# Pair rows gathered whole, stored to HBM and loaded back by quadrant

**Profile.** The page is one execution under the profiler, slowest core; times in us unless marked ns, Lnnn a source line. Parts: engine busy times, 40 slices in busy tenths (PEclk is TensorE's granted clock), DMA queues, the critical chain, the costliest instruction groups (busy, mean ns, idle before and its releaser), DMA issues.

```text
span 573.1 us, 6187 instructions
## 1 busy us (share of the span) xinstructions
PE 534.6 (93%) x2352; PEld 440.6 (77%) x2352; DVE 395.6 (69%) x364; ACT 235.7 (41%) x280; POOL 227.7 (40%) x183
## 2 busy tenths in 40 slices
PE   4899999699998929999999959999999999999998
PEld 4787788588887718878887848788888888888886
DVE  7468797489895547697957756788898553986531
ACT  3656765265662334433436334444124622121132
POOL 4710048731577788700005885443785060000000
PEclk8799999989999969999999979999999999999999
DMA  7861553045766456543446434243329697333000
GB/s 237 306 237 68 174 191 104 24 160 202 243 205 235 160 183 209 183 144 127 148 146 202 156 116 151 75 126 102 118 80 327 248 336 183 112 108 110 2 0 0
DMA packets 33117, 89.38 MB, mean 156 GB/s; under 512 B 11232, under 2 KB 11360, under 8 KB 33088
## 3 DMA queue, kind: packets, MB, share of 16 engines
q1 hardware_dynamic: 15984, 57.26, 29.8%
q0 software_dynamic: 14592, 23.12, 12.9%
q10 hardware_dynamic: 2512, 8.61, 3.9%
HBM read 107.81 MB, written 4.20 MB: 195 GB/s over the span
## 4 chain that ended last, share of the span: by engine, by line
PE 70%; DVE 9%; issue 7%; DMA 6%; ACT 4%; POOL 3%; POOLq 0%; ACTq 0%; DVEq 0%
PE gemm L1301 23%; PE gemm L1303 23%; PE gemm L1302 23%; DMA rows<-tables,pair_index 4%; ACT bop L564 3%; POOL rows L469 2%; DVE bop L961 2%; DVE w_lo L951 2%; PE gemm L1308 1%; DVE el_a L1017 1%; DMA not_rows<-tables,not_index 1%; ACT w_hi L558 1%; DMA el_a<-nt_rows,nt_index 1%; DVE el_b L1017 1%; DVE keep L947 1%
## 5 line engine op out<-in xcount | busy, mean ns | idle before, releaser
L1301 PE MATMUL gemm<-bop,w_hi 128*128 128x512 f32 x576 | 228.5, 397 | 26.9 <-DVE w_lo L951 14.9
L1302 PE MATMUL gemm<-bop,w_hi 128*128 128x512 f32 x576 | 226.3, 393 | 0.0
L1303 PE MATMUL gemm<-bop,w_lo 128*128 128x512 f32 x576 | 226.3, 393 | 0.0
L469 POOL DMA_INDIRECT rows<-tables,pair_index x96 | 125.0, 1302 | 167.9 <-DVE el_a L1017 138.3
L1301 PEld LDWEIGHTS gemm<-bop,w_hi 128*128 128x128 f32 x576 | 109.6, 190 | 53.8 <-DVE w_lo L951 18.7
L558 ACT ACTIVATE w_hi<-w_raw 128x1024 fp32r<-128x1024 f32 x77 | 81.1, 1058 | 162.9 <-PE gemm L1301 133.8
L951 DVE TENSOR_TENSOR w_lo<-w_raw,w_hi 128x1024 fp32r<-128x1024 f32 x77 | 93.7, 1218 | 58.3 <-ACT w_hi L558 58.3
L1303 PEld LDWEIGHTS gemm<-bop,w_lo 128*128 128x128 f32 x576 | 109.4, 190 | 23.2
L1302 PEld LDWEIGHTS gemm<-bop,w_hi 128*128 128x128 f32 x576 | 109.7, 191 | 22.4
L457 POOL DMA_INDIRECT rest_in<-tables,rest_index x32 | 47.9, 1498 | 37.6 <-DVE rest_acc L1187 13.0
L558 ACT ACTIVATE w_hi<-keep 128x1024 fp32r<-128x1024 f32 x16 | 17.0, 1060 | 62.5 <-DVE keep L942 41.6
(11 more groups left out here) (146 smaller groups left out, 584.9 us busy)
## 6 DMA issues: line engine op xcount, KB each, us to landing
w_raw<-weights SPq DMA_DIRECT2D x109, 512.0 KB, 3.3
nt_again<-nt_rows ACTq DMA_DIRECT2D x4, 1024.0 KB, 10.2
nt_rows<-nt_even ACTq DMA_DIRECT2D x2, 1024.0 KB, 5.5
nt_rows<-nt_odd ACTq DMA_DIRECT2D x2, 1024.0 KB, 4.4
rest_in<-rest_acc POOLq DMA_DIRECT2D x16, 128.0 KB, 10.6
rows<-tables,pair_index POOLq DMA_INDIRECT x96
rest_in<-tables,rest_index POOLq DMA_INDIRECT x32
el_a<-nt_rows,nt_index POOLq DMA_INDIRECT x16, 3.8
```

The lines of the kernel that those rows point to most:

```text
L469: nc.gpsimd.indirect_dma_start(out=dst[:, i, :], out_offset=None, in_=row_quarters, in_offset=bass.IndirectOffsetOnAxis(ap=pair_index[:, p ...
L1301: first = nc.tensor.matmul(bank, wh, high, start=start, stop=False, skip_group_check=goes_on)
L1302: nc.tensor.matmul(bank, wh, low, start=False, stop=False, skip_group_check=goes_on)
L1303: return first, nc.tensor.matmul(bank, wl, high, start=False, stop=stop, skip_group_check=goes_on)
```

**Timings so far.**

- median of three runs: 574.27 us
- profiled execution, its time and its span: 574.91 us, 573.1 us
- TensorE matmuls busy: 534.6 us, 93%
- VectorE, ScalarE, GpSimd busy: 395.6, 235.7, 227.7 us
- mean DMA rate: 156 GB/s
- weight chunk, 512 KB, issue to landing: 3.3 us
- gathers of quarter rows, issues: 96, mean 1302 ns

**Reference program.**

```python
e = jnp.stack([tbl_0[ids[:, 0]], ..., tbl_7[ids[:, 7]]], axis=1)          # 512 x 8 x 1024
x_not = jnp.take(e, not_idx, axis=1)
t = jnp.tanh(relu(x_not @ Wn1 + bn1) @ Wn2 + bn2)
iv = e.at[:, not_idx, :].set(t)
def pair_fuse(pairs, W1, b1, W2, b2):
    v = jnp.concatenate([jnp.take(iv, pairs[:, 0], axis=1), jnp.take(iv, pairs[:, 1], axis=1)], axis=-1)
    return relu(v @ W1 + b1) @ W2 + b2
and_out = pair_fuse(and_pairs, Wa1, ba1, Wa2, ba2)                        # two pairs
or_out = pair_fuse(or_pairs, Wo1, bo1, Wo2, bo2)                          # one pair
z = (and_out.sum(axis=1) + or_out.sum(axis=1) + rest) / count             # rest: the fields in no pair
y = relu(relu(concatenate([z, dense_ctx], axis=1) @ W_top1 + b_top1) @ W_top2 + b_top2) @ W_top3
```

**Modification.** GpSimd gathers the pair rows of a unit whole, one indirect DMA to a unit, into one of two new buffers and stores them to a scratch tensor in HBM, all 24 units early. The SyncE queue, between weight chunks, loads each unit from there by four quadrant transfers into the buffer that the transpose reads. The transposes are spread one to a slot, ordered by half of the batch, and the patches are reordered. The second new buffer shares its place with `nt_odd`, so ScalarE waits for the last store before it writes there. The indices for quarter rows fall away, two high and low parts of OR units move a few slots, and in NOT1 and NOT2 one high weight part goes ahead of a unit.

```diff
+TURNS = tuple((2 * side + e, 2 * half + u) for side in range(2) for half in range(2) for e in range(2) for u in range(2)
+              ) + tuple((e, u) for e in (4, 5) for u in range(BT))
+TURN_SLOTS = (5, 6, 7, 8, 9, 10, 11, 12, 19, 20, 21, 22, 23, 24, 25, 26, 44, 45, 46, 48, 50, 52, 54, 56)
+ROWS_RING = 2
+def load_after(slot):
+    return next(n for n in range(RAW, len(LOADS)) if FREED[n - RAW][2] > slot)
+ROWS_AHEAD = tuple(load_after(TURN_SLOTS[n - ROWS_RING] + 2 if n >= ROWS_RING else 2 * n + 4) for n in range(len(TURNS)))
...
-        rows = over("rows", [P, 2, H], ROWS_AT)
+        rows = over("rows", [P, ROWS_RING, H], ROWS_AT)
+        row_places = (over("row_place", [P, H], ROWS_AT + ROWS_RING * H * 4), over("row_place_two", [P, H], KEEP_AT + 8192))
...
         def _(sp):
+            def load_quarters(n):
+                sp.wait_ge(rows_stored[n % 4], rows_pair(n))
+                if n >= ROWS_RING:
+                    sp.wait_ge(turned, n - ROWS_RING + 1)
+                for q in range(QUARTERS):
+                    sp.dma_start(rows[SQ * q:SQ * q + SQ, n % ROWS_RING, :].rearrange("r (g w) -> r g w", w=QW),
+                                 pair_rows[n].rearrange("(g r) w -> r g w", r=SQ)[:, :, QW * q:QW * q + QW]
+                                 ).then_inc(row_quadrants[n % 4], 16)
             for n, chunk in enumerate(LOADS):
+                for t, load in enumerate(ROWS_AHEAD):
+                    if load == n:
+                        load_quarters(t)
...
-            def gather_unit(p, u):
-                if BT * p + u >= 2:
-                    pool.wait_ge(turned, BT * p + u - 1)
-                dst = rows[:, u % 2, :].rearrange("p (g w) -> p g w", w=QW)
-                for i in range(PER_UNIT):
-                    g = PER_UNIT * u + i
-                    nc.gpsimd.indirect_dma_start(
-                        out=dst[:, i, :], out_offset=None, in_=row_quarters,
-                        in_offset=bass.IndirectOffsetOnAxis(ap=pair_index[:, p, g:g + 1], axis=0),
-                        bounds_check=ROWS * QUARTERS - 1, oob_is_err=False).then_inc(rows_in[u], 16)
+            def gather_unit(n):
+                p, u = TURNS[n]
+                if n >= 2:
+                    pool.wait_ge(rows_stored[(n - 2) % 4], rows_pair(n - 2))
+                gather_rows(row_places[n % 2][:], pair_index[:, p, u:u + 1], rows_in[n % 4])
+            def store_unit(n):
+                pool.wait_ge(rows_in[n % 4], rows_pair(n))
+                pool.dma_start(pair_rows[n], row_places[n % 2][:]).then_inc(rows_stored[n % 4], 16)
             def gather_not(p, n, done):
                 mu, half = n // 2, n % 2
-                pool.wait_ge(turned, BT * p + 2 * half + 2)
+                pool.wait_ge(turned, turns_until(p, half))
...
+            gather_unit(0)
+            for n in range(1, len(TURNS)):
+                if n == 20:
+                    gather_both(0, C11, nt_a[C11])
+                gather_unit(n)
+                store_unit(n - 1)
+            store_unit(len(TURNS) - 1)
+            gather_both(1, C11, nt_b[C11])
+            gather_both(0, C22, nt_a[C22])
+            gather_both(0, C21, nt_a[C21])
+            gather_both(1, C21, nt_b[C21])
+            gather_both(0, C12, nt_a[C12])
...
             def finish(stage, n, m):
+                if stage == NOT2 and n == C22 and m == 0:
+                    act.wait_ge(rows_stored[(len(TURNS) - 1) % 4], rows_pair(len(TURNS) - 1))
...
-            def turn(p, u):
-                dve.wait_ge(rows_in[u], rows_pair(p))
+            def turn(n):
+                p, u = TURNS[n]
+                dve.wait_ge(row_quadrants[n % 4], quadrants_in(n))
+                if n in LAST_UNIT_THERE:
+                    dve.wait_ge(x_ready, LAST_UNIT_THERE[n] - 1)
...
+    aps["pair_rows"] = [nc.dram_tensor(f"pair_rows{n}", (P, H), F32, kind="Internal").ap() for n in range(len(TURNS))]
```

More of the change, by code:

```diff
@@ L26 @@
 SQ = 32
-GROUPS = B // SQ
-PER_UNIT = GROUPS // BT
+PER_UNIT = P // SQ
 DENSE = 16
@@ L143, in when, with turns_until @@
     return 2 * slot_of(stage, kind, HALVES[stage] - 1, m // 2) + m % 2 + 1
+TURNS = tuple((2 * side + e, 2 * half + u) for side in range(2) for half in range(2) for e in range(2) for u in range(2)
+              ) + tuple((e, u) for e in (4, 5) for u in range(BT))
+TURN_SLOTS = (5, 6, 7, 8, 9, 10, 11, 12, 19, 20, 21, 22, 23, 24, 25, 26, 44, 45, 46, 48, 50, 52, 54, 56)
+ROWS_RING = 2
+LAST_UNIT_THERE = {0: 4, 4: 6, 8: 11, 12: 13, 16: 21, 20: 23}
+def turns_until(p, half):
+    return TURNS.index((p, 2 * half + 1)) + 1
 def raw_freed():
@@ L149, in raw_freed @@
     for q, s in enumerate(SLOTS):
+        known = len(freed)
         if s.kind == P6:
@@ L160, in raw_freed @@
             freed.append(("w", q + 1))
+        freed[known:] = [(*f, q) for f in freed[known:]]
     return freed
@@ L170 @@
 FREED = raw_freed()
+def load_after(slot):
+    return next(n for n in range(RAW, len(LOADS)) if FREED[n - RAW][2] > slot)
+ROWS_AHEAD = tuple(load_after(TURN_SLOTS[n - ROWS_RING] + 2 if n >= ROWS_RING else 2 * n + 4) for n in range(len(TURNS)))
 C_BN1, C_BN2, C_BA1, C_BA2, C_BO1, C_BO2, C_BT1, C_BT2, C_W3, PARAMS = 0, 8, 16, 24, 32, 40, 48, 52, 54, 56
-K_VOC, K_LAST, K_BASE, K_IOTA, K_QUADRANT, K_NT, CONSTS = 0, 8, 16, 24, 32, 33, 34
-HEAD_IDS = (BT + GROUPS) * FIELDS
+K_VOC, K_LAST, K_BASE, K_IOTA, K_NT, CONSTS = 0, 8, 16, 24, 32, 33
+HEAD_IDS = BT * FIELDS
 HEAD = HEAD_IDS + PICKED + CONSTS
@@ L184 @@
 ROWS_AT = KEEP_AT + 16384
-A_AT = ROWS_AT + 8192
+A_AT = ROWS_AT + (ROWS_RING + 1) * H * 4
 B_AT = A_AT + 32768
@@ L201, in constants, with build @@
     row[:, K_IOTA:K_IOTA + 8] = np.arange(8)
-    row[:, K_QUADRANT] = np.arange(P) // SQ
     row[:, K_NT] = np.arange(P) + int(BIG)
     return row
-def build(nc, head, params, tables, weights, dense_t, w_dense, nt_rows, out):
+def build(nc, head, params, tables, weights, dense_t, w_dense, pair_rows, nt_rows, out):
     with ExitStack() as ctx:
@@ L258, in build @@
         head_i = sb("head_i", [P, HEAD], I32)
-        row_id = sb("row_id", [P, BT + GROUPS, FIELDS])
+        row_id = sb("row_id", [P, BT, FIELDS])
         not_index = sb("not_index", [P, 2, BT], U32)
-        pair_index = sb("pair_index", [P, PAIR_ELEMENTS, GROUPS], U32)
+        pair_index = sb("pair_index", [P, PAIR_ELEMENTS, BT], U32)
         nt_index = sb("nt_index", [P, PAIR_ELEMENTS], U32)
@@ L273, in build @@
         not_row = scratch[:, 0, 192:192 + 2 * BT].rearrange("p (s t) -> p s t", s=2)
-        pair_row = scratch[:, 0, 256:256 + PAIR_ELEMENTS * GROUPS].rearrange("p (s t) -> p s t", s=PAIR_ELEMENTS)
+        pair_row = scratch[:, 0, 256:256 + PAIR_ELEMENTS * BT].rearrange("p (s t) -> p s t", s=PAIR_ELEMENTS)
         pick = scratch[:, 1, 0:PICKED * FIELDS].rearrange("p (s f) -> p s f", s=PICKED)
@@ L282, in build @@
         fld_neg = scratch[:, 4, 0:PICKED]
-        pair_work = scratch[:, 5:7, :].rearrange("p t b -> p (t b)")[:, 0:PAIR_ELEMENTS * GROUPS * FIELDS]
+        pair_work = scratch[:, 5, 0:PAIR_ELEMENTS * BT * FIELDS]
         def halves(ap):
@@ L335, in and_block @@
             return and_raw[0 if n in (C11, C22) else 1][:, 0 if n in (C11, C21) else 1, :]
-        row_quarters = tables.rearrange("r (q w) -> (r q) w", q=QUARTERS)
         head_in = sem("head_in")
@@ L348, in build @@
         rows_in = [sem(f"rows_in{s}") for s in range(4)]
+        rows_stored = [sem(f"rows_stored{s}") for s in range(4)]
+        row_quadrants = [sem(f"row_quadrants{s}") for s in range(4)]
         flipped = sem("flipped")
@@ L399, in build, with rows_pair, quadrants_in @@
         block_ctx = ctx.enter_context(nc.Block())
-        def rows_pair(p):
-            return 16 * PER_UNIT * (p + 1)
+        def rows_pair(n):
+            return 16 * (n // 4 + 1)
+        def quadrants_in(n):
+            return 16 * QUARTERS * (n // 4 + 1)
         def rows_rest(field):
-            return rows_pair(PAIR_ELEMENTS - 1) + 16 * (field + 1)
+            return rows_pair(len(TURNS) - 1) + 16 * (field + 1)
         def loaded(engine, n):
@@ L440, in _ @@
                 if n >= RAW:
-                    by, count = FREED[n - RAW]
+                    by, count, _ = FREED[n - RAW]
                     sp.wait_ge(s_done if by == "s" else w_ready, count)
@@ L487, in _ @@
                     gather_rows(not_rows[:, BT * f + bt, :], not_index[:, f, bt:bt + 1], not_in[bt])
-            nc.gpsimd.memset(rows[:], 0.0).then_inc(rows_clear, 1)
-            pool.wait_ge(rows_clear, 1)
+            for place in row_places:
+                nc.gpsimd.memset(place[:], 0.0).then_inc(rows_clear, 1)
+            pool.wait_ge(rows_clear, 2)
             pool.wait_ge(index_done, 1)
-            for p in range(2):
-                for u in range(BT):
-                    gather_unit(p, u)
@@ L496, in _ @@
[L496 to L512, removed]
@@ L513, in _ @@
-            for p in range(2):
-                gather_not(p, C12, nt_a[C12])
```

(87 more changed lines are left out.)

**Forecast.** TensorE was taken to bound the kernel, at 93% of the span. Removing 24 us of waits and about 6 us of clock loss gave 574 - 30 = 544 us; allowing 12 us for store waits and slower weights gave 556 us, range 543 to 574.

**Outcome.** The edit cost 6.5% of the run time.

The changed kernel takes 611.47 us (median of four runs, 609.1 to 614.06) against 574.19 us before: a ratio of 1.0646, with a 95% interval of 1.0595 to 1.0698. It is slower, where a gain to 556 us was forecast. The profiled execution took 609.1 us with a span of 607.2 us; TensorE's matmuls are busy for 532.9 us, nearly as long as before (534.6 us), but that is 88% of the span instead of 93%.

The account below looks back on a forecast made before the run.

Parts of the forecast that it names:

- the time of one unit in the ring: GpSimd's gathers and stores through two buffers: 5 to 6 us a unit, so 24 units end at 140 to 165 us.
- The sizes of the landings: In one buffer's turn, a gather lands in 3.6 to 5.9 us and a store in some 4 us.
- ScalarE's arrival: ScalarE would reach its write of the second-stage result, which must await the last store, at about 159 us.
- the slack to TensorE: Some 5 us between ScalarE's arrival at the second-stage write and TensorE; 12 us allowed for this and slower weight loads.
- The prediction's worst case: Stores crowd the DMA engines: 8 us a unit, last landing 212 us, TensorE waits some 45 us, 590 us; slower: chance 0.14.
- 30 us of gains: All waits at stake and the clock loss after them gone: 574 - 30 = 544 us.
- 24 us of waits: TensorE's four operand waits at stake, 4.4, 1.4, 11.5 and 6.8 us, would go as small gathers leave the path.
- 6 us of granted clock: Lower clock after waits costs 2.6 us over 52 us, 1.5 us over 29 us, with a third, about 6 us.
- the 11.5 us wait for one patched operand: TensorE's wait for a low operand whose 3.93 us patch GpSimd reaches only after its row gathers; counted among removable waits.

**Why the prediction was wrong.**

**The main cause.** The changed kernel took 611.5 us where 556 us was forecast. ScalarE may not write the second-stage result before the last of 24 stores of pair rows has landed, because the second gather buffer shares its space. It came to that wait at 161.7 us and left it at 218.3 us, 56.6 us later; TensorE stood 49.9 us for it. With that wait gone the rest of the change pays: with the last eight units moved behind the AND patches and ScalarE waiting for the 16th store, at nearly the same traffic up to there, the kernel took 555.3 us, 0.9588 of the kernel before, against 1.0646 for the change.

**The step that failed: the time of one unit in the ring.** The prediction took one buffer's turn, a gather issue, its landing, a store issue and its landing, as 10 to 12 us and halved it for two buffers: 5 to 6 us a unit (the rows of 128 samples), the last store at 140 to 165 us. Measured were 8.3 us a unit and 218.2 us. The halving assumes that the two turns overlap freely. The program does not allow it: a store is issued only after the next unit's gather, and that gather waits until the store before has landed. So one store is under way at a time, and each unit costs a store's landing, 0.7 us until the next instruction starts and 1.0 us of gather issue. In a stretch where nothing else used the DMA engines the store landed in 5.2 us, just after the gather issued ahead of it, and a unit took 7.0 us; the last store, with no gather ahead, landed in 2.9 us, and so did the quickest store behind a gather that moved no rows. With a third buffer a unit took 5.3 us at still heavier DMA load. That kernel took 582.0 us, for two patches (GpSimd's gathers of NOT2 results) held up the last units by 29.6 us; with these patches moved behind the last store as well it took 562.6 us, 0.9731 of before, with no wait of ScalarE for a store.

**The sizes of the landings were the smaller part of that step.** Between 34.61 and 158.96 us gathers landed in 5.6 us and stores in 6.2 us on average, counted from the start of their issue. With the two steps between them, 0.3 and 0.7 us, a turn took 12.8 us, above the 10 to 12 us of the forecast. Halved it would be 6.4 us a unit and not 8.3 us. By this estimate, 1.9 us of the miss for each unit comes from the order and 0.4 to 1.4 us from the landings; the forecast's landings were read from a trace with traffic and so held part of the load already.

**The DMA load counted as well as the order.** The undisturbed 7.0 us holds for units whose gather moves rows; eight of the 24 are elements that a patch fills later, their gathers move no rows, and such a unit took 4.8 us at the least. In the loaded stretch the two kinds took 9.4 and 7.4 us on average, so the load lengthened a unit by about 2.5 us. Without it the last store would have landed at about 25 + 14 x 7.0 + 8 x 4.8 + 4.6 + 2.9 = 169 us, an estimate (4.6 us is the last step, which issues no gather): 7 us after ScalarE's arrival, about the slack that TensorE has. So the wait of 56.6 us took both, an order that lets one store run at a time and landings stretched by the load. Of the two, the order was changed with the load left in place (the third buffer and the patches moved), and the wait went. Of the load, only the loads back from HBM were left out, 8 MB up to there: that took 0.8 us off a unit and left a wait of 45.2 us (585.6 us, one run). No run took away the rest of it.

**What was right.** The wait was named, with ScalarE's arrival (159 us forecast, 161.7 us measured) and the slack to TensorE (5 us forecast; 56.6 - 49.9 = 6.7 us measured). The prediction's worst case, 8 us a unit and the last store at 212 us, has nearly the numbers that came, but it has them from stores that crowd the DMA engines alone. That a gather depends on the other buffer's store does not stand in the prediction, and that the numbers agree is in part luck. Its 590 us was too low, for it still counted 30 us of gains.

**The gains were over-sized too.** The forecast had 24 us of waits and 6 us of granted clock going away. With the last eight units later, and so the long wait out of the way, the gain was 0.0412 x 577.7 = 24 us against the kernel before in the same runs. In that kernel's profiled execution, the slowest of its four, the waits for low weight halves and for the patched operand fell from 14.9 + 11.5 = 26.4 us to 3.2 + 8.2 = 11.4 us, and the matmuls were busy for 534.9 us against 534.6 us, so there the clock gave nothing back; the mean granted clock was 0.976 in it, up to 0.988 in the other three, and 0.970 before. Of the four waits that were summed, those of 4.4, 1.4 and 6.8 us shrank to 1.8 us at most, but the 11.5 us wait for one patched operand stayed at 7.5 us, and at 8.7 us in the change. It hangs not only on GpSimd being free: ScalarE's store of the block that it patches took 10.6 us to land and the patch 8.8 us, where the patch took 3.9 us before. A wait whose engine is named in the profile was counted as gone when that engine was freed, and the transfers behind it took its place.

**What to carry to other kernels.**

The time of one round in a ring of buffers need not be its turn divided by the number of buffers: write down the issue order and find the longest loop of "this waits for that", here store lands, gather issues, other store issues. Size its parts by landings under the traffic that the change itself brings (3 to 9 us here for a store that lands in 2.9 us alone), and look whether all rounds move the same bytes. Where a buffer borrows space that is due at a fixed time, multiply the loop by the number of rounds before that time, and send ahead of it only the rounds that need it (16 of 24 here). An instruction that waits for late data, such as a patch, holds up whatever stands behind it on its engine, so a faster ring may end far later than its rate says until that instruction is moved.

**What was unexpected of the hardware.**

- A store of 512 KB issued on GpSimd's queue about 1 us after a gather of the same size landed 5.2 us later in an otherwise idle stretch, 1.3 us after that gather; the last store, with no gather ahead, took 2.9 us, and so did the quickest store behind a gather that moved no rows. The Trainium skill, "DMA: Bandwidth & Descriptors", section "Two DMAs through the same engine are not ordered", says that within one queue of one DMA engine descriptors start in order but are pipelined. These times agree with it, but they would also fit two transfers that simply share the engines; no run here separates the two.
- Within that stretch the ring of two buffers kept the DMA engines 0.52 busy at 151 GB/s. From 30 to 115 us, beside the other traffic, it kept them 0.90 busy at 278 GB/s, and the ring of three 1.00 busy at 318 GB/s.
- TensorE stood from 172 to 221.9 us. Its granted clock was 0.50 from 188.5 to 209.6 us, half of full speed and so the 1.2 GHz level; from 230 to 260 us, with work again, the mean was 0.89.
